# Making the ternary w1 in pieces inside the attention loop instead of in a stage of its own

**Profile.** The page is one execution under the profiler, slowest core; times in us unless marked ns, Lnnn a source line. Parts: engine busy times, 40 slices in busy tenths (PEclk is TensorE's granted clock), DMA queues, the critical chain, the costliest instruction groups (busy, mean ns, idle before and its releaser), DMA issues. The chain is left out here.

```text
span 4521.9 us, 32380 instructions; the slowest of 8 cores (4501.2 to 4521.9 us)
## 1 busy us (share of the span) xinstructions
PE 1767.2 (39%) x8500; PEld 929.1 (21%) x8500; DVE 3161.3 (70%) x4471; ACT 980.8 (22%) x1805; POOL 60.0 (1%) x116
## 2 busy tenths in 40 slices
PE   0056333337533302333243223433323333209999
PEld 0022111113111101222122222222212222104444
DVE  3323388854288877888988888888888888843333
ACT  2200122210122211322322223322223222201111
POOL 0000100000000000000000000000000000000000
PEclk9998766668866656766666666666666666659999
DMA  5631644421333333010000001000000000034442
GB/s 173 165 58 47 120 73 75 72 52 19 90 70 74 72 96 113 7 25 25 25 1 25 25 25 25 2 25 25 25 25 20 6 25 19 19 117 158 156 154 104
DMA packets 196265, 275.50 MB, mean 61 GB/s; under 512 B 64370, under 2 KB 132210, under 8 KB 194036
## 3 DMA queue, kind: packets, MB, share of 16 engines
q1 hardware_dynamic: 163572, 189.53, 15.2%
q0 software_dynamic: 14080, 41.95, 6.0%
q10 hardware_dynamic: 18432, 41.97, 2.8%
HBM read 196.83 MB, written 83.91 MB: 62 GB/s over the span
## 5 line engine op out<-in xcount | busy, mean ns | idle before, releaser
L644 PE MATMUL ps_a<-xqF,tw 128*128 128x258 bf16 (+1 forms) x1024 | 201.0, 361 | 913.8 <-DVE ubuf L712 745.7
L357 PE MATMUL ps_s<-kf,qf 128*128 128x512 bf16 x1024 | 289.9, 453 | 559.7 <-ACT disc L508 557.4
L773 ACT ACTIVATE vt<-ubuf,cbcol,cwcol 128x256 f32<-128x256 f32 x512 | 301.7, 598 | 839.9 <-DVE ubuf L712 806.5
L677 DVE TENSOR_TENSOR accb<-accb,rbuf 128x2048 bf16<-128x2048 bf16 x256 | 313.6, 1225 | 19.0
L644 PEld LDWEIGHTS ps_a<-xqF,tw 128*128 128x128 bf16 x1024 | 119.0, 123 | 982.3 <-issue 946.2
L644 PE MATMUL ps_s<-xqF,tw 128*128 128x258 bf16 (+1 forms) x2048 | 303.1, 304 | 20.6 <-DVE ubuf L712 19.4
L686 DVE SCALAR_TENSOR_TENSOR vt<-ubuf,cwcol,vt 128x256 f32<-128x256 f32 x512 | 248.1, 485 | 80.2 <-issue 68.7
L689 DVE SCALAR_TENSOR_TENSOR vt<-ubuf,cwcol,vt 128x256 f32<-128x256 f32 x512 | 248.2, 485 | 40.1 <-issue 2.2
L357 PEld LDWEIGHTS ps_s<-kf,qf 128*128 128x128 bf16 x1024 | 112.7, 112 | 737.5 <-issue 661.0
L721 DVE TENSOR_REDUCE maxM<-ubuf 128x256 f32<-128x8192 f32 x16 | 247.5, 15467 | 10.2 <-ACT ubuf L763 10.2
L758 ACT ACTIVATE iqq<-zscr,c 128x2048 int32<-128x2048 f32 x64 | 128.1, 2002 | 573.8 <-DVE zscr L661 573.8
(11 more groups left out here) (150 smaller groups left out, 2951.8 us busy)
## 6 DMA issues: line engine op xcount, KB each, us to landing
hqs<-hqst SPq DMA_DIRECT2D x16, 2048.0 KB, 8.9
wstage<-w1T SPq DMA_DIRECT2D x8, 2048.0 KB, 8.0
wstage<-w2T SPq DMA_DIRECT2D x32, 512.0 KB, 4.3
xres<-x_tm SPq DMA_DIRECT2D x32, 512.0 KB, 6.0
q2st<-w2T POOLq DMA_DIRECT2D x32, 512.0 KB, 9.1
x1s<-x1t ACTq DMA_DIRECT2D x32, 512.0 KB, 9.6
qstage<-w1T SPq DMA_DIRECT2D x8, 2048.0 KB, 8.2
xres<-x1s SPq DMA_DIRECT2D x32, 512.0 KB, 7.4
```

What stands on the lines that cost most here:

```text
L357: m = t.matmul(ps_s[kb][:, :], qf[:, dc * S + q * 128: dc * S + q * 128 + 128], kf[:, dc * S + kb * 512: dc * S + (kb + 1) * 512], start=( ...
L644: m = t.matmul(banks4[hc % 4][:, 0:W], tw[:, dc * H + hc * 128: dc * H + hc * 128 + 128], xqF[:, (par * DC + dc) * WW + (lo - w0): (par * ...
L677: v.tensor_tensor(out=accb[:], in0=accb[:], in1=rbuf[:], op=ALU.add)
L773: a.activation(out=vt1[:, (hc % 4) * T1W2:(hc % 4) * T1W2 + T1], in_=ubuf[:, hc * T1W2 + 1:hc * T1W2 + 1 + T1], func=AF.Identity, scale=cw ...
```

**Timings so far.**

- time, median of 3 (lowest to highest): 4520.71 us (4509.79 to 4520.87)
- time of the profiled execution: 4523.64 us, span 4521.9 us, slowest of 8 cores
- spans of the 8 cores: 4501.2 to 4521.9 us
- granted TensorE clock, mean of a core: 0.718 to 0.721
- PE / DVE / ACT busy share of the span: 39% / 70% / 22%
- one query tile of the second attention block (from the first score matmul at 1400.36 us to that of the next tile at 1428.70 us): 28.34 us, of which the 32 score matmuls 9.67 us
- waits of VectorE for `q2z` in the loop: 39.8 us in 25 of 32 tiles
- load of `tw` from `t2q` in the last stage, 32 loads of 256 KB: median 9.0 us from issue to landing

**Computes.**

```python
def attn(x):                               # x: 16 x 2048 x 1024
    q, k, v = split(x @ w_qkv.T, 3)
    att = softmax((q @ k.T) * scaling)
    y = einsum('bqk,bvd->bqd', att, v)     # sum over k and sum over v, apart
    return layernorm(x + y @ w_fc.T + b_fc) * gamma + beta
def weight_quant(w):                       # ternary
    scale = 1.0 / clip(mean(abs(w)), 1e-5)
    return clip(round(w * scale), -1, 1) / scale
def ffn(x):                                # w1: 4096 x 1024, w2: 1024 x 4096
    h = act_quant(x) @ weight_quant(w1).T
    h = silu(depthwise_conv1d(h, conv_w, conv_b))    # 3 taps along the sequence
    return act_quant(h) @ weight_quant(w2).T
x = layernorm(x + attn(x))
x = layernorm(x + ffn(x))
```

**Modification.**

`W2K`, the number of pieces for each query tile, goes from 1 to 2, and the pieces of the loop are now 64: the 32 of w2 first, then 32 of w1, each a 128 x 1024 block. So the first attention block makes all of w2 and the second all of w1. The pieces of w1 are stored to a new HBM tensor `t1q`. Buffers and waits of the loop stay as they are. The stage that made w1 in SBUF becomes one that loads `tw` from `t1q` with 8 transfers of 1 MB.

```diff
--- before.py
+++ after.py
@@ -24,7 +24,8 @@
 NHQ = 3
 EPS = 1e-5
 QSCALE = float(D) ** (-0.5)
-W2K = HC // (NSEQ * ST)
+NW = 2 * HC
+W2K = NW // (NSEQ * ST)
 
 
 def _ap(handle, offset, dims):
@@ -58,6 +59,7 @@
     hqs = nc.dram_tensor("hqs", [NT1, HC, 128, T1], BF16, kind="Internal").ap()
     f1s = nc.dram_tensor("f1s", [T, 1], F32, kind="Internal").ap()
     vrow_d = nc.dram_tensor("vrow_d", [NSEQ, D], F32, kind="Internal").ap()
+    t1q = nc.dram_tensor("t1q", [D, H], BF16, kind="Internal").ap()
     t2q = nc.dram_tensor("t2q", [H, D], BF16, kind="Internal").ap()
 
     identf_d = nc.inline_tensor(np.eye(128, dtype=np.float32), "c_identf")
@@ -198,9 +200,15 @@
                 g.dma_start(out=wbuf[:, dc * D:(dc + 1) * D],
                             in_=wqT[dc * 128:(dc + 1) * 128, :]).then_inc(xa_ld, 16)
 
+        def piece(c, w2, w1):
+            if c < HC:
+                return w2[c * 128:(c + 1) * 128, :]
+            k = c - HC
+            return w1[(k // 4) * 128:(k // 4 + 1) * 128, (k % 4) * D:(k % 4 + 1) * D]
+
         def load_w2(g, c):
             g.dma_start(out=q2st[:, (c % 2) * D:(c % 2 + 1) * D],
-                        in_=w2T[c * 128:(c + 1) * 128, :]).then_inc(w2_ld[c % 2], 16)
+                        in_=piece(c, w2T, w1T)).then_inc(w2_ld[c % 2], 16)
 
         for s_i in range(NSEQ):
 
@@ -369,8 +377,8 @@
                         load_w2(g, 1)
                     for c in w2c:
                         g.wait_ge(w2_t, c + 1)
-                        g.dma_start(out=t2q[c * 128:(c + 1) * 128, :], in_=t2st[:]).then_inc(w2_st[c % 2], 16)
-                        if c + 2 < HC:
+                        g.dma_start(out=piece(c, t2q, t1q), in_=t2st[:]).then_inc(w2_st[c % 2], 16)
+                        if c + 2 < NW:
                             load_w2(g, c + 2)
 
                 @block.vector
@@ -517,44 +525,25 @@
                             if c >= 1:
                                 a.wait_ge(w2_t, c)
                             a.activation(out=q2z[:], in_=q2st[:, (c % 2) * D:(c % 2 + 1) * D], func=AF.Identity,
-                                         scale=wqcols[:, 1:2], bias=zcol[:, 0:1]).then_inc(w2_z, 1)
+                                         scale=wqcols[:, 1 - c // HC:2 - c // HC], bias=zcol[:, 0:1]).then_inc(w2_z, 1)
                     epilogue(ST - 1)
                     a.wait_ge(x_st[0], 24 * ST)
                     a.wait_ge(x_st[1], 24 * ST)
         with nc.Block() as block:
             @block.gpsimd
             def _(g):
-                g.wait_ge(w2_st[0], 8 * HC)
-                g.wait_ge(w2_st[1], 8 * HC)
+                g.wait_ge(w2_st[0], 8 * NW)
+                g.wait_ge(w2_st[1], 8 * NW)
 
 
     tw = sb(stack, "tw", [128, DC * H], BF16)
-    t_ld = [sem("t_ld0"), sem("t_ld1")]
-    t_q = sem("t_q")
-    with ExitStack() as st, nc.Block() as block:
-        qstage = [sb(st, f"qstage{i}", (128, H), F32) for i in range(2)]
-        qz = sb(st, "qz", (128, H), F32)
-        qa = sb(st, "qa", (128, H), F32)
-
+    t_ld = sem("t_ld")
+    with nc.Block() as block:
         @block.sync
         def _(s):
             for c in range(DC):
-                if c >= 2:
-                    s.wait_ge(t_q, c - 1)
-                s.dma_start(out=qstage[c % 2][:], in_=w1T[c * 128:(c + 1) * 128, :]).then_inc(t_ld[c % 2], 16)
-
-        @block.vector
-        def _(v):
-            for c in range(DC):
-                v.wait_ge(t_ld[c % 2], 16 * (c // 2 + 1))
-                v.tensor_scalar(out=qz[:], in0=qstage[c % 2][:], scalar1=wqcols[:, 0:1], scalar2=None,
-                                op0=ALU.mult).then_inc(t_q, 1)
-                v.drain()
-                v.tensor_scalar(out=qa[:], in0=qz[:], scalar1=0.5, scalar2=None, op0=ALU.is_ge)
-                v.drain()
-                v.scalar_tensor_tensor(out=tw[:, c * H:(c + 1) * H], in0=qz[:], scalar=-0.5, in1=qa[:],
-                                       op0=ALU.is_le, op1=ALU.subtract)
-                v.drain()
+                s.dma_start(out=tw[:, c * H:(c + 1) * H], in_=t1q[c * 128:(c + 1) * 128, :]).then_inc(t_ld, 16)
+            s.wait_ge(t_ld, 16 * DC)
 
 
     def tgeom(i):
```

**Outcome.** Run time went up by 5.5%.

| | before | changed |
|---|---|---|
| time, median (lowest to highest, 4 runs each) | 4517.99 us (4509.79 to 4520.87) | 4803.38 us (4736.3 to 4820.72) |
| ratio | | 1.0551, 95% interval 1.0438 to 1.0663 |
| span of the profiled execution, slowest core | 4521.9 us | 4733.6 us |
| spans of its 8 cores | 4501.2 to 4521.9 us | 4599.5 to 4733.6 us |

The kernel became slower by 285 us, twice the 139 us that were forecast, and outside the range. The runs also spread over 84 us where they had spread over 11. The ratio goes by two of the four executions (4736.3 and 4794.4 us) and leaves out the other two as disturbed; by it the kernel lost 249 us.

What follows compares the result with a forecast made beforehand. VectorE was taken to bound the attention tiles: 4521 + 186 (5.8 us in each of 32 tiles) + 10 (first tiles) - 52 (stage of w1) = 4665, stated as 4660 us, range 4625 to 4695 us.

Steps and rivals of the forecast that it cites:

- the 139 us that were forecast: The whole kernel's predicted slowdown: 4660 us, from 4521 us before the change.
- That VectorE sets the length of a tile: Attention blocks: a tile takes 28.34 us, its score matmuls 9.67 us; work or wait added to VectorE's order lengthens the tile.
- What the stage of w1 gives back: Stage of w1: 85.4 us removed, a load of perhaps 33 us in its place, giving back 52 us.
- VectorE's own operations: Second piece in each tile: operations of 0.69 and 1.22 us, with drains about 2.1 us, 67 us for 32 tiles.
- The wait for the store: Between a tile's two pieces: VectorE waits for the first store, 0.56 us to its issue and 3.1 us to land.
- the 3.1 us: Median landing time of the first piece's store, taken from the profile of the kernel before.
- The 10 us that were added "for the first tiles": First tiles of the attention loop: stores there took up to 13.3 us to land, which may add another 10 us.

**Why the prediction was wrong: the right wait, at a third of its size.**

**The main cause.** The changed kernel makes two ternary pieces at the end of each of 32 query tiles, with one buffer for the result, so VectorE stands still between the pieces until the store of the first has landed. That wait was 3.0 to 4.0 us in a tile on the quietest cores and 8 to 14 us where both cores of a pair ran in step (they went on from it at the same time). Both variants that show the cause were measured against the changed kernel with one FFN load made plain, which took 4846.6 us in the median, or 4811 us by the two of its four executions without a lowered granted clock. With a second buffer for the result besides, the kernel took 4602.2 us; with the single buffer kept and the 4-byte stores of the row scales left out, 4612.5 us. So the wait exists for want of a buffer, and it is long because of these small stores. Beside these variants the kernel before took 4528.5 us, so some 200 of the 283 us from there to 4811 are the long wait.

**That VectorE sets the length of a tile: right.** Everything added to it appeared in the tile: 28.5 us before, 33.4 us in the first block and 34.2 us in the second on quiet cores, 38 to 44 us in step.

**What the stage of w1 gives back, forecast 52 us: right in size.** The stage now loads the finished ternary w1 and makes nothing. From its first load to that of the next stage it took 84.8 us before and 31.0 us after on the same core, 53.8 us less.

**VectorE's own operations, 2.1 us a tile: right.** 0.69 and 1.22 us, unchanged, some 66 us in 32 tiles. They alone outweigh the gain, so the second piece on this engine couldn't pay even without a wait.

**The wait for the store, forecast 0.56 + 3.1 = 3.7 us a tile: the step that failed.** The forecast took 0.56 us from VectorE's last operation to the issue of the store, and 3.1 us for its landing. On quiet cores the wait was a little less: 107 us in 32 tiles on one of them, where 118 were forecast. But the metric is the slowest core. In the profiled execution of the changed kernel one pair was in step for nearly the whole first attention block and another for the end of the second, and there the wait was some 6 to 8 us longer in each tile, about 100 us for a block of 16 tiles. In all profiled executions with one buffer and the small stores, cores never in step ended at 4599 to 4630 us, the pair that was in step for its last tiles alone at 4668 to 4670, cores in step for the first block at 4698 to 4741, and the one pair that was in step for the first block and the last five tiles of the second at 4819. The other three executions of the changed kernel have spans but no trace; that their slowest pairs, at 4793 to 4819 us, were in step for more than one block is inferred from these marks.

**Where the 3.1 us came from.** The forecast took one median over both attention blocks of one core. In the kernel before, that core's stores had landed at a median of 9.3 us in the first block and 2.4 us in the second, and the median of the whole hid both. With these two in place of 3.1 the forecast's own sum gives 16 x 12.0 + 16 x 5.1 = 273 us for the tiles and about 4742 us for the kernel, an estimate near the lowest of the four executions (4736 us). The 10 us that were added "for the first tiles" read the maximum of 13.3 us as an exception of the start, where it belonged to a whole block.

**That quiet cores ended below the forecast is in part luck.** On one of them the waits and operations put in 173 us and the stage gave back 54, which makes 119 us, but its span grew by 80 only (4519.7 to 4599.5 us). The main piece of the difference is that it reached its first piece 19 us earlier than in the profiled execution before (500 against 519 us). Over all cores and profiled kernels that moment lies between 500 and 532 us, so it isn't an effect of the change; what sets it wasn't looked into.

**Why the lateness repeats: read from the timelines.** Before the change the late landings cost nothing, since nothing waited for them within 28 us; two cores of a pair that happened to be close wouldn't stay there for it. In the changed kernel both cores of a pair are released when the late completions arrive. The one that is ahead waits longer: in one pair 8.9 against 3.2 us when it was 10 us ahead, then 12.3 against 8.4 us when it was 4 us ahead, and from the third tile on both go on within 0.3 us and meet again in each tile. With a second buffer the stores of two neighbours 4.8 us apart landed late as well (medians of 7.8 and 11.5 us), but the cores kept their distance through the block. With the small stores left out two neighbours 3 us apart did so too, and in neither variant was a pair longer than the others by such a wait.

**How the small stores delay the large one: partly shown.** The 512 bytes of row scales, 128 writes of 4 bytes, took 7.1 us to land on a quiet core and 14.2 us in step, while a 512 KB store issued 2.3 us ahead of them landed in 2.7 us. Without them the 256 KB store behind them on the same queue landed in 2.0 us instead of 5.2 (or 11.7 in step), and the ternary piece's store, on another queue, in 2.3 us where it had taken about 9 in step. That these writes hold up the completions behind them, across queues when the neighbour's are under way too, is shown by this; at which place of the memory path they do isn't. Nor did any run without these writes have two neighbours less than 2.9 us apart, so what the large stores alone do at 0.3 us is not shown. The Trainium skill's page "DMA: Bandwidth & Descriptors", section "Specifications", says that writes under 512 bytes are done by reading, changing and writing back; no run here shows that, but the lateness of 4-byte writes to HBM agrees with it. The Trainium skill's page "HBM Reference", section "Specifications (TRN2)", says that the two cores of a pair share one HBM domain's bandwidth; the traces agree in that only cores of one pair ever fell into step, but bandwidth was hardly the shortage, since taking 512 bytes out of a tile's traffic removed the lateness.

**The loads behind the store are not it.** With both of a tile's loads of unfinished weights issued after its second store, three of four pairs were in step again and the kernel took 4714.2 us, against 4537.9 us for the kernel before beside it. The loads make the waits in step 1 to 2 us longer.

**What stays open.** With two buffers the kernel still took 74 us more than the kernel before did beside it (4602.2 against 4528.5 us); 112 - 55 = 57 us of that were worked out beforehand (two operations, a wait of 1.4 to 1.5 us for ScalarE's second scaling, less the stage). The profiled execution of this variant shows where some of the rest is: four of its cores took 4550 to 4561 us, the other four 4590 to 4600, and these ran stretches at a lower granted clock. Two of them had 0.74 and 0.76 against 0.84 in the q and k block between the attention blocks, which took 24 to 27 us longer; two had 0.86 to 0.87 against 0.95 in the last stage, which took 44 to 47 us longer. Why the clock was lower was not sought.

From which distance a pair falls into step isn't settled either. In the three profiled executions with one buffer and the small stores, all six pairs that were 4 to 6 us apart at their first waits were in step within the first block, and of the six that were 8 to 13 us apart one was (10 us), and one more late in the second. Closeness alone isn't enough, though: in the second block three pairs began 3 to 5 us apart; two of them never fell into step there and the third only for the last five tiles. What differs between the blocks wasn't looked into.

**What to carry to other kernels.**

Before a transfer's landing is put on the path of a loop, read its landing time for each stretch and for more than one core, not as one median of the span; a wide range between the minimum and the maximum is a second case that needs its own explanation. Moving a second piece of work behind the first in the same tile turned a buffer that was free by lapse of time into a wait, so double the buffers together with the pieces. A store of a few bytes a row is the first to try removing or gathering where something waits for a store issued after it.

**What the hardware showed that was not expected.**

- 512 bytes in 128 writes of 4 bytes took 7.1 us to land, 14.2 us when the neighbour of the pair did the same, against 2.7 us for 512 KB in long rows.
- They delay completions of stores issued up to 10 us later, on another engine's queue too when the neighbour does the same: 2.3 us became 9 us.
- In the kernel before the change, the landing of a 256 KB store went with how far apart the two cores of a pair stood: medians of 6.9 to 12.7 us at 3.5 to 5.8 us apart, 2.4 to 2.6 us at 11 and 14 us apart.
- Two cores with no data in common can lock step through such a wait: from 10 us apart to 0.3 us within three tiles, and then for the rest of the block, at about 100 us a block.
